# Order of TensorE's batch products and of the GATv2 score product in a graph network's softmax sweeps

## The chip, the cores and the metric

One NeuronCore of a Trainium2 chip runs the whole network in one launch. The time is that of the program on the device, in microseconds, as the median of several runs. Five engines work side by side, each through its own instruction stream and in order: TensorE (PE; its weight loads are shown apart as PEld), VectorE (DVE), ScalarE (ACT), GpSimd (POOL) and SyncE (SP). They meet only at semaphores: an instruction that waits holds up everything behind it on its engine.

## The reference, cut to what matters

A graph of 3125 nodes and 50000 edges (in the first two layers also a loop at each node) goes through four residual layers, each followed by a layer norm. The first three weigh their edges by a softmax over the edges that end in the same node:

```python
# layer 0, twice: GATv2 (2 heads of 64, then of 128 channels)
e = leaky_relu(xl[src] + xr[dst], 0.2)
logit = einsum('ehc,hc->eh', e, att)
a = exp(logit - segment_max(logit, dst)[dst])
out = segment_sum((a / segment_sum(a, dst)[dst])[:, :, None] * xl[src], dst) + b
# layer 1: GAT (8 heads), the logit is a sum of two node values
alpha = leaky_relu(alpha_l[src] + alpha_r[dst])
...
# layer 2, three times: HGT (8 heads), the logit is a product of rows
scores = sum(Q[dst] * kt, -1) / scale * mu[edge_type]
...
```

Layer 3 (GIN) only adds rows up and has no softmax.

## The kernel before, in words

Each of these passes is one call of `edge_pass(kind, ...)`. The sorted edges lie in 464 tiles of 128; two tiles are a group, eight groups a batch, and there are 29 batches, 232 groups. Each engine has a function `slot_fn(i, w)` that it calls once for each slot, w counting the slots of two batches; the loop over them is `slots`. A slot works on several groups at once, each at its own stage, by the lags in `LAG`: in slot s TensorE makes the *target products* of group s-2 (L1055, the node's own row spread to its edges; for GATv2 also L1058, which adds the gathered rows), VectorE makes the scores of group s-3, the rows of group s-14 are *weighed* (on VectorE at L1189, for GATv2 on ScalarE at L1155), TensorE adds the weighed rows of group s-15 up (the *sums*, L1099), and VectorE adds the sums of group s-16 to the nodes (L1286). GpSimd gathers the rows (L1015) into two batch buffers, each place as soon as its old rows have been weighed and their scores made. SP loads or stores the spreading matrices, released by the target products.

Once a batch, at fixed slots, the softmax is closed over tiles:

- slot 2 of the batch's eight (`LOGITS`): VectorE lays the batch's logits out;
- slot 3 (`TURN_LOGITS`, `IN_TILE`): TensorE transposes them (L1032); VectorE runs a maximum forth and back within each tile (the scans, L1225 and L1226) and puts the tiles' ends into columns, `spread_cols` (L1228 to L1231);
- slot 4 (`ACROSS`): TensorE spreads these columns over the lanes (L1064); VectorE takes the borders in (L1238), runs two more scans (L1242, L1244), subtracts the maxima (L1254), and at its slot's end makes `head_rhs` (L1297 to L1304); ScalarE takes the exponential (L1131), the *powers*;
- slot 5 (`POWERS`): TensorE spreads `head_rhs` (the scale product, L1069) and transposes the powers (L1080), once VectorE or ScalarE has weighed the last group of the batch before; VectorE scales at L1311;
- slot 6: ScalarE copies the transposed powers (L1137), and the weighing of this batch begins.

The order within a slot is written out by hand. TensorE before: transposed logits, turns of one-hot matrices (first pass of layer 0 only, L1038), target products, spread columns, scale product and powers, sums. VectorE before: score product of HGT (L1206), weighing, scans in the tile, scans across, score product of GATv2 (L1261) or scores of GAT (L1266) and HGT (L1269), adding to the nodes, GATv2's scores (L1289), `head_rhs`, L1311, logits. TensorE's target products wait until VectorE (for GATv2: ScalarE's ReLU, L1120) has read the PSUM bank two groups before; GATv2's score product waits for that ReLU. ScalarE makes the one-hot matrices for GAT and HGT (L871), which wait for the sums.

## Time and profile before

| what | us |
|---|---|
| median of 3 runs | 8779.47 |
| lowest and highest run | 8772.20, 8789.83 |
| the profiled execution | 8792.52 |
| its span, first to last instruction | 8790.7 |

The mean granted TensorE clock of the profiled execution is 0.826 of full speed. Over the whole span PE is busy 65%, DVE 55%, POOL 42% and ACT 32%. A row of the trace gives the start, the length, the engine, the line and the operation, and in brackets how long the engine had been idle before and what released it. "issue" is idle time in which the engine waited for nothing that the profile shows; "remote" is a release that the profile cannot place. A group's row gives its number of records, busy time and mean length, and after the second bar its idle time by releaser. An fp32 product appears as two records, and ends of TensorE's records are modelled.

### The profile page before, as it was taken

How to read it: one execution, taken by the hardware profiler on the slowest of the kernel's cores; microseconds unless marked ns; L12 is line 12 of the kernel's file. 1: busy time of each engine (PE TensorE's matmuls, PEld its weight loads, DVE VectorE, ACT ScalarE, POOL GpSimd, SP SyncE). 2: the span in 40 equal slices, each digit the busy share in tenths (PEclk: the TensorE clock that was granted, in tenths of full speed). 3: DMA queues.
4: the chain of work that ended last, by engine and by line, in shares of the span. 5: the costliest groups of instructions: out<-in, count | busy, mean ns of one | idle time of the engine just before them, and what ended most of it. 6: DMA issues, size and time to landing. Idle time of an engine off the chain costs nothing. (4 is left out here: it accounts for less than half of the span.)

```text
span 8790.7 us, 115062 instructions
## 1 busy us (share of the span) xinstructions
PE 5757.4 (65%) x25450; PEld 4564.0 (52%) x25451; DVE 4862.6 (55%) x13284; ACT 2772.5 (32%) x9159; POOL 3694.4 (42%) x3856
## 2 busy tenths in 40 slices
PE   2555456665888656765666687666796666755556
PEld 1444346664677445554445476455585454643345
DVE  7444235443666644544677765777765777752223
ACT  0111024443555434442333323333233333210015
POOL 0444435553565235551455501555303555246640
PEclk9999987877999856667788898888897888876678
DMA  1000123333455334452566623655414656213330
GB/s 26 2 2 2 18 74 109 107 104 86 141 159 149 83 91 117 117 113 87 171 179 180 177 66 100 181 175 176 125 66 151 180 174 181 68 43 91 91 73 15
DMA packets 453631, 933.98 MB, mean 106 GB/s; under 512 B 109900, under 2 KB 207110, under 8 KB 453126
## 3 DMA queue, kind: packets, MB, share of 16 engines
q0 software_dynamic: 209536, 582.56, 24.9%
q1 hardware_dynamic: 239520, 346.64, 12.3%
q10 hardware_dynamic: 4326, 2.03, 0.1%
q8 instruction: 86, 1.41, 0.1%
q14 instruction: 163, 1.34, 0.0%
HBM read 789.17 MB, written 141.76 MB: 106 GB/s over the span
## 5 line engine op out<-in xcount | busy, mean ns | idle before, releaser
L1099 PE MATMUL bank<-arena,onehots 128*128 128x264 f32 (+3 forms) x6496 | 2079.3, 456 | 548.4 <-issue 255.7
L1055 PE MATMUL bank<-arena,spreads 128*128 x5568 | 1645.8, 409 | 863.2 <-DVE raw L1269 407.6
L1015 POOL DMA_INDIRECT arena<-tab_l,slot_typed x1392 | 1321.1, 949 | 1280.9 <-DVE arena L1189 497.1
L1099 PEld LDWEIGHTS bank<-arena,onehots 128*128 128x128 f32 x6496 | 1393.0, 235 | 894.4 <-issue 404.8
L1055 PEld LDWEIGHTS bank<-arena,spreads 128*128 128x128 f32 x5568 | 1153.2, 235 | 1258.0 <-issue 1114.5
L1015 POOL DMA_INDIRECT arena<-tab_l,slot_src x928 | 892.5, 962 | 761.9 <-issue 258.5
L871 ACT ACTIVATE onehots<-iota_row,slot_loc 128x128 f32<-128x128 f32 x1856 | 639.9, 392 | 1574.0 <-remote 664.5
L1286 DVE TENSOR_TENSOR acc<-acc,bank 128x264 f32 (+3 forms) x1624 | 656.6, 404 | 616.9 <-remote 374.8
L1189 DVE TENSOR_TENSOR arena<-arena,bank 128x512 f32<-128x512 f32 x928 | 632.4, 682 | 473.7 <-remote 261.0
L1206 DVE TENSOR_TENSOR bank<-bank,arena 128x512 f32<-128x512 f32 x696 | 482.9, 694 | 356.5 <-remote 280.1
L1015 POOL DMA_INDIRECT arena<-tab_l0a,slot_src x464 | 451.2, 972 | 530.7 <-ACT arena L1155 166.7
L1015 POOL DMA_INDIRECT arena<-tab_l0b,slot_src x464 | 465.5, 1003 | 459.5 <-DVE raw L1289 128.3
L647 POOL DMA_INDIRECT rec_dram<-arena x417 | 408.6, 980 | 469.0 <-DVEq L580 315.9
L1155 ACT ACTIVATE arena<-arena,stats 128x64 f32<-128x64 f32 (+1 forms) x1856 | 538.9, 364 | 9.4 <-PE bank L1099 3.3
L1058 PE MATMUL bank<-arena,ident 128*128 128x128 f32 (+1 forms) x1856 | 506.5, 359 | 0.0
L1269 DVE TENSOR_REDUCE raw<-bank 128x16 f32<-128x512 f32 x696 | 476.3, 684 | 3.8
L2323 POOL TENSOR_TENSOR arena<-arena 128x2 f32<-128x2 f32 x104 | 72.1, 694 | 902.4 <-DVE arena L2372 902.4
L1120 ACT ACTIVATE arena<-bank 128x256 f32<-128x256 f32 (+1 forms) x464 | 226.1, 487 | 620.7 <-PE bank L1058 331.4
L875 ACT ACTIVATE onehots<-onehots 128x256 f32<-128x256 f32 x928 | 386.9, 417 | 29.3
L1058 PEld LDWEIGHTS bank<-arena,ident 128*128 128x128 f32 x1856 | 365.1, 220 | 28.6
L1261 DVE TENSOR_TENSOR arena<-arena,att 128x256 f32<-128x256 f32 (+1 forms) x464 | 257.1, 554 | 208.3 <-ACT arena L1120 155.7
L862 DVE TENSOR_TENSOR onehots<-iota_row,slot_loc 128x256 f32<-128x256 f32 x464 | 195.2, 423 | 309.9 <-remote 163.0
(376 smaller groups left out, 8296.3 us busy)
## 6 DMA issues: line engine op xcount, KB each, us to landing
spreads<-spread_dram SPq DMA_DIRECT2D x580, 256.0 KB
tab_l<-arena SPq DMA_DIRECT2D x150, 384.0 KB, 3.3
spread_dram<-spreads SPq DMA_DIRECT2D x116, 256.0 KB
onehot_dram<-onehots SPq DMA_DIRECT2D x58, 512.0 KB
onehots<-onehot_dram SPq DMA_DIRECT2D x58, 512.0 KB
arena<-tab_l,slot_typed POOLq DMA_INDIRECT x1392
arena<-tab_l,slot_src POOLq DMA_INDIRECT x928
arena<-tab_l0a,slot_src POOLq DMA_INDIRECT x464
```

What stands on the lines that cost most here:

```text
L647: pool.indirect_dma_start(out=rec_dram[:, :], out_offset=bass.IndirectOffsetOnAxis(ap=row, axis=0), in_=record, in_offset=None, bounds_che ...
L871: act.activation(onehots[:, x.a, t, :], iota_row[:, :], ACT.Abs, scale=-1.0, bias=loc[:, ds(BT * x.batch + t, 1)]).then_inc(S["distance"]. ...
L875: act.activation(both, both, ACT.Relu, scale=-1.0, bias=1.0).then_inc(S["oh_made"].sem, 1)
L1015: pool.indirect_dma_start(out=rows_sb[:, a, t, half:half + width], out_offset=None, in_=table[:, :], in_offset=bass.IndirectOffsetOnAxis(a ...
L1055: mm = pe.matmul(z[x.k % 2][:, t, 0:cw], spreads[:, x.k, t * P:t * P + P], qtab[:, block_no[w], 0:cw], start=True, stop=not gatv2)
L1058: mm = pe.matmul(z[x.k % 2][:, t, 0:cw], ident[:, :], rows_sb[:, x.a, GT * x.k + t, in0:in0 + cw], start=False, stop=True)
L1099: mm = pe.matmul(sums[x.k % 2], onehots[:, x.a, GT * x.k + t, :], rhs, start=t == 0, stop=t == GT - 1)
L1155: op = act.activation(wt[:, t, lanes, 0:C], rows_sb[:, x.a, GT * x.k + t, in0 + h * half:in0 + (h + 1) * half] .rearrange("p (r c) -> p r ...
L1189: dve.tensor_tensor(wt[:, :, :, 0:C], lane_split(src, C), p.unsqueeze(3).to_broadcast([P, GT, H, C]), ALU.mult)\
L1206: dve.tensor_tensor(pr, pr, src[:, :, 0:D], ALU.mult).then_inc(S["multiplied_rows"].sem, 1)
L1269: dve.tensor_reduce(r, lane_split(pr, C), AX, ALU.add).then_inc(S["raw_made"].sem, 1)
L1286: dve.tensor_tensor(av, av, sums[x.k % 2], ALU.add).then_inc(S["added_up"].sem, 1)
```

## The change

Three blocks of code move within their slot function; none is altered.

- TensorE spreads the batch's columns (L1064) directly behind the transposed logits, ahead of the turns and the target products of slot 4.
- TensorE's scale product and the powers' transposes (L1066 to L1080) go behind the sums of slot 5.
- VectorE's GATv2 score product (L1261) goes to the head of the slot's work, ahead of the scans within the tile and across.

```diff
--- before.py
+++ after.py
@@ -1030,6 +1030,11 @@
                             if needed(x.batch):
                                 pe.wait_ge(S["scale_in"].sem, S["scale_in"].at(x.batch))
                             pe.transpose(plt, logits[:, :], ident[:, :]).then_inc(S["logits_turned"].sem, 1)
+                        x = at_batch(i, w, ACROSS)
+                        if x and not gin:
+                            pe.wait_ge(S["cols_made"].sem, S["cols_made"].at(x.batch + 1))
+                            pe.matmul(pcols, same_head[:, :], spread_cols[:, :], start=True, stop=True)\
+                              .then_inc(S["cols_spread"].sem, 1)
                         x = Group(i, w, LAG["turn"])
                         if x.there and first:
                             pe.wait_ge(S["oh_made"].sem, S["oh_made"].at(x.g + 1))
@@ -1058,27 +1063,6 @@
                                     mm = pe.matmul(z[x.k % 2][:, t, 0:cw], ident[:, :],
                                                    rows_sb[:, x.a, GT * x.k + t, in0:in0 + cw], start=False, stop=True)
                             mm.then_inc(S["target_spread"].sem, 1)
-                        x = at_batch(i, w, ACROSS)
-                        if x and not gin:
-                            pe.wait_ge(S["cols_made"].sem, S["cols_made"].at(x.batch + 1))
-                            pe.matmul(pcols, same_head[:, :], spread_cols[:, :], start=True, stop=True)\
-                              .then_inc(S["cols_spread"].sem, 1)
-                        x = at_batch(i, w, POWERS)
-                        if x and not gin:
-                            pe.wait_ge(S["scale_rhs"].sem, S["scale_rhs"].at(x.batch + 1))
-                            pe.matmul(pscale, ones[:, :], head_rhs[:, :], start=True, stop=True)\
-                              .then_inc(S["scale_spread"].sem, 1)
-                            pe.wait_ge(S["powers_made"].sem, S["powers_made"].at(x.batch + 1))
-                            if gatv2:
-                                if needed(x.batch):
-                                    pe.wait_ge(S["powers_kept"].sem, S["powers_kept"].at(x.batch))
-                            else:
-                                if needed(BG * x.batch):
-                                    pe.wait_ge(S["weighted_made"].sem, S["weighted_made"].at(BG * x.batch))
-                            if gat:
-                                pe.transpose(PS[7][:, P:2 * P], final_max[:, :], ident[:, :])
-                            pe.transpose(PS[7][:, 0:P], powers[:, :], ident[:, :])\
-                              .then_inc(S["powers_turned"].sem, 1)
                         x = Group(i, w, LAG["add_up"])
                         if x.there:
                             if gin:
@@ -1099,6 +1083,22 @@
                                 mm = pe.matmul(sums[x.k % 2], onehots[:, x.a, GT * x.k + t, :], rhs,
                                                start=t == 0, stop=t == GT - 1)
                             mm.then_inc(S["summed"].sem, 1)
+                        x = at_batch(i, w, POWERS)
+                        if x and not gin:
+                            pe.wait_ge(S["scale_rhs"].sem, S["scale_rhs"].at(x.batch + 1))
+                            pe.matmul(pscale, ones[:, :], head_rhs[:, :], start=True, stop=True)\
+                              .then_inc(S["scale_spread"].sem, 1)
+                            pe.wait_ge(S["powers_made"].sem, S["powers_made"].at(x.batch + 1))
+                            if gatv2:
+                                if needed(x.batch):
+                                    pe.wait_ge(S["powers_kept"].sem, S["powers_kept"].at(x.batch))
+                            else:
+                                if needed(BG * x.batch):
+                                    pe.wait_ge(S["weighted_made"].sem, S["weighted_made"].at(BG * x.batch))
+                            if gat:
+                                pe.transpose(PS[7][:, P:2 * P], final_max[:, :], ident[:, :])
+                            pe.transpose(PS[7][:, 0:P], powers[:, :], ident[:, :])\
+                              .then_inc(S["powers_turned"].sem, 1)
 
                     slots(pe, slot_fn)
 
@@ -1199,6 +1199,12 @@
                         xl = Group(i, w, LAG["logit"])
                         pr = z[xl.k % 2][:, :, 0:cw]
                         src = rows_sb[:, xl.a, GT * xl.k:GT * xl.k + GT, :]
+                        if xl.there and gatv2:
+                            dve.wait_ge(S["activated"].sem, S["activated"].at(xl.g + 1))
+                            dve.tensor_tensor(score_terms(xl), score_terms(xl),
+                                              att[:, 0:cw].rearrange("p (r c) -> p r c", r=2).unsqueeze(1)
+                                              .to_broadcast([P, GT, 2, half]), ALU.mult)\
+                               .then_inc(S["multiplied_rows"].sem, 1)
                         if xl.there and not gin and not gatv2:
                             dve.wait_ge(S["target_spread"].sem, S["target_spread"].at(xl.g + 1))
                             dve.wait_ge(arrived[xl.a][xl.k].sem, arrived[xl.a][xl.k].at(32 * (xl.use + 1)))
@@ -1256,13 +1262,7 @@
 
                         r = raw[:, xl.a, 0:BT * (2 if gatv2 else H)].rearrange("p (t h) -> p t h", t=BT)
                         r = r[:, GT * xl.k:GT * xl.k + GT, :]
-                        if xl.there and gatv2:
-                            dve.wait_ge(S["activated"].sem, S["activated"].at(xl.g + 1))
-                            dve.tensor_tensor(score_terms(xl), score_terms(xl),
-                                              att[:, 0:cw].rearrange("p (r c) -> p r c", r=2).unsqueeze(1)
-                                              .to_broadcast([P, GT, 2, half]), ALU.mult)\
-                               .then_inc(S["multiplied_rows"].sem, 1)
-                        elif xl.there and gat:
+                        if xl.there and gat:
                             dve.tensor_tensor(r, pr, src[:, :, D:D + H], ALU.add).then_inc(S["raw_made"].sem, 1)
                         elif xl.there and hgt:
                             dve.wait_ge(S["multiplied_rows"].sem, S["multiplied_rows"].at(xl.g + 1))
```

## Rows read from the trace of the kernel before

**Rows 1.** Stretches: length, PE, PEld, DVE, ACT, POOL busy, clock, DMA share, GB/s

```profile
2165.00:3001.00 836.00, 694.82 (x2958) 565.04 (x2956) 506.21 (x1218) 452.22 (x1479) 458.84 (x457) 0.94 0.51 144
3157.00:3986.00 829.00, 559.71 (x2059) 441.46 (x2059) 404.84 (x1249) 331.62 (x1248) 445.03 (x464) 0.66 0.43 113
4215.00:5092.00 877.00, 584.49 (x2030) 428.33 (x2030) 647.79 (x1451) 297.72 (x1010) 439.34 (x463) 0.82 0.59 173
```

**Rows 2.** Timeline of one L2 batch, slots 4 to 6

```profile
4614.01 2.07 PE L1055 MATMUL bank<-arena,spreads 128*128 x4 [6.35 <-DVE raw L1269]
...
4616.49 0.19 DVE L1238 TENSOR_TENSOR carried<-bank,tile_border 128x33 f32<-128x33 f32 x1 [1.10 <-PE bank L1064]
...
4620.04 0.31 PE L1069 MATMUL bank<-head_rhs,ones 128*128 128x8 f32 x2
...
4621.49 1.13 PE L1099 MATMUL bank<-arena,onehots 128*128 128x264 f32 x4
...
4621.98 0.22 DVE L1311 TENSOR_SCALAR rescale<-bank,straddle 128x8 f32<-128x8 f32 x1
...
4624.09 0.69 DVE L1189 TENSOR_TENSOR arena<-arena,bank 128x512 f32<-128x512 f32 x1 [0.22 <-ACT stats L1137]
```

**Rows 3.** DVE's waits over the L2 sweeps: total us, times, longest us

```profile
DVE bank L1206 <- remote: 280.1, 60, 9.1
...
DVE arena L1189 <- remote: 95.3, 45, 4.5
...
DVE carried L1238 <- PE bank L1064: 82.1, 77, 2.1
...
DVE arena L1189 <- ACT stats L1137: 48.9, 77, 0.9
```

**Rows 4.** Two L2 batches, scan to scan, and two waits in the first

```profile
6945.62:6974.23 28.61, 21.72 (x72) 15.67 (x70) 22.21 (x50) 10.31 (x35) 15.17 (x16) 0.77 0.59 183
7184.40:7211.60 27.20, 18.76 (x72) 13.42 (x70) 22.26 (x51) 10.42 (x35) 14.40 (x16) 0.94 0.62 188
...
6953.16 0.69 DVE L1189 TENSOR_TENSOR arena<-arena,bank 128x512 f32<-128x512 f32 x1 [0.84 <-ACT stats L1137]
...
6973.20 0.19 DVE L1238 TENSOR_TENSOR carried<-bank,tile_border 128x33 f32<-128x33 f32 x1 [0.88 <-PE bank L1064]
```

**Rows 5.** L1: timeline of slot 5, and one of DVE's waits in the sweep

```profile
3452.10 1.02 PE L1055 MATMUL bank<-arena,spreads 128*128 x4 [0.45 <-DVE raw L1266]
...
3452.99 0.59 PE L1069 MATMUL bank<-head_rhs,ones 128*128 128x8 f32 x2
...
3454.02 0.22 DVE L1311 TENSOR_SCALAR rescale<-bank,straddle 128x8 f32<-128x8 f32 x1
...
3454.22 2.02 PE L1099 MATMUL bank<-arena,onehots 128*128 128x272 f32 x4
...
DVE acc L1286 <- PE bank L1099: 53.6, 28, 2.3
```

**Rows 6.** Layer 0: PE's waits (L0a, L0b), DVE's (L0a), one L0b batch

```profile
PE bank L1069 <- DVE head_rhs L1304: 64.7, 18, 6.3
PE bank L1069 <- DVE head_rhs L1304: 40.0, 22, 5.4
...
DVE onehots L862 <- remote: 163.0, 56, 5.0
...
DVE carried L1238 <- remote: 49.7, 13, 5.2
...
L1261 DVE TENSOR_TENSOR arena<-arena,att 128x256 f32<-128x256 f32 x232 | 97.3, 419 | 43.0 <-ACT arena L1120 29.9 <-issue 12.9
...
2651.73 0.59 PE L1055 MATMUL bank<-arena,spreads 128*128 x2
...
2653.46 0.30 PE L1064 MATMUL bank<-spread_cols,same_head 128*128 128x33 f32 x2
...
2657.99 0.39 PE L1069 MATMUL bank<-head_rhs,ones 128*128 128x8 f32 x2 [1.52 <-DVE head_rhs L1304]
```

## The prediction

> **What bounds the kernel now.** I began with the busy times by stretch, since the change touches only the six softmax sweeps [rows 1]: layer 0 twice (L0a, L0b), layer 1 (L1), layer 2 three times (L2; the two sweeps not shown are alike). No engine is full. VectorE works 648 of 877 us in L2, TensorE 695 of 836 in L0b, and in L1 nothing is over 68%. So the sweeps are chains of waits, and the question is which wait ends last in a batch of eight slots.
>
> Next I read one L2 batch in order of time [rows 2]. VectorE makes the batch's columns (L1231), reduces the slot's scores (L1269), and needs the columns back, spread over the lanes (L1238), a slot later. TensorE is idle by then, but its order is against it: the target products L1055 stand ahead, they wait for L1269, take 2.07 us at the 1.2 GHz level, and only then comes the spreading product L1064. VectorE idles 1.10 us. From there on it has no gap of note until L1189 waits 0.22 us for ScalarE's copy of the powers. ScalarE is late because its one-hots wait for the sums L1099, and these stood behind the powers' transposes. Over the three L2 sweeps the two waits come to 82.1 and 48.9 us [rows 3].
>
> A third wait is larger: 280.1 and 95.3 us at L1206 and L1189, in 105 pieces over 87 batches, ended by something that the profile cannot place ("remote") [rows 3]. I have no cause for it. The question is whether it eats what the chain gives up. Two batches, scan to scan, speak against that [rows 4]: with VectorE busy for 22.2 us in both, one lasts 28.61 us, with 0.88 us waited at L1238 and 0.84 for the powers, the other, with next to none of either, 27.20. Its clock was also higher (0.94 against 0.77), which is why its columns came in time; still the time saved there was kept.
>
> **The change, part by part.** It removes no instruction and adds none, and moves no DMA: SP's and POOL's programs stay, and only what they wait for (target products; weights and scores) shifts.
>
> *Spread columns first.* At the head of slot ACROSS TensorE now waits for L1231; queued behind are the slot's turns (L0a), target products and sums, and ScalarE's copies wait for those. In L2 and L1 that holds nothing up, as the target products need raw scores which VectorE makes after L1231. In L2 the spreading product can start by 4614.01 at the latest, where the target products do, and VectorE comes for it at 15.39 (4616.49 less 1.10), 1.4 us later; a short product fits even at the slow level. The wait goes: 82 us. The bound below is nothing, if the unplaced wait eats it.
>
> *Powers behind the sums.* The sums need weights of the slot before, which are there in L2, so they fill the time until the transposes may run. L1099 ends earlier, ScalarE follows, and the 48.9 us go. The price: the scale product L1069 now follows the sums, and VectorE waits for it at L1311. In [rows 2] VectorE gets there 1.63 us after L1069 ends; the sums take 1.13 us, so nothing is lost. With target products of 2.07 us and sums slowed alike, about 1.0 us would be. Bounds: 0 and 87 us over 87 batches; as TensorE ran at full level in that slot, I take 0.2 us each, 17 us. L2 in all: 82 + 49 - 17 = 114 us.
>
> *L1.* VectorE is half idle [rows 1], and TensorE has no gap of note from 3452.10 through the sums [rows 5], so an earlier L1286 mostly spends time that VectorE had to spare. What counts is the 0.45 us that TensorE waited for L1266, whose scores come earlier with L1238: 0.45 x 29 = 13 us. Bounds: the whole wait at L1286, 54 us; or a loss, for VectorE reaches L1311 0.44 us after L1069 ends, and sums of 2.02 us now stand between: 1.6 x 29 = 46 us.
>
> *L0b.* TensorE is nearly full and waits 40.0 us for head_rhs, 22 times, 1.8 us each [rows 6]. In the batch shown L1064 runs at 2653.46 behind target products begun at 2651.73, so the columns could be spread 1.7 us earlier, and the 1.52 us wait would go whole. The score product, moved ahead, fills VectorE's waits for columns and leaves the stretch between scans and head_rhs. But weights come from ScalarE, after the exponential, so the sums are ready hardly before head_rhs; and a score product whose ReLU is late now holds the scans. I take 25 of the 40 us; bounds 40 gained and 15 lost (0.5 us x 29 at L1311).
>
> *L0a.* TensorE waits 64.7 us for head_rhs in 18 batches, 3.6 us each, and VectorE 49.7 us at L1238 without a placed cause [rows 6]. The score product, 0.42 us, stands ahead of scans that had their data: 29 x 0.42 = 12 us lost, and turns and target products can now be held by the columns. Against it I put 1.1 us a batch in 18 batches, a third of the wait, 20 us. Net gain 8; bounds 65 gained, 30 lost.
>
> **Sum:** 114 + 13 + 25 + 8 = 160 us. The profiled execution took 8792.5 us (span 8790.7, the rest around it), which gives 8632.5; it lies 13.0 us above the median of the runs, 8779.5, and the same sum from there gives 8619.5. I say 8620. The runs spread over 0.2%, about 18 us, which is about what can be told from no change.
>
> **The rivals.**
> *Taken back in L2* (0.17). The unplaced wait lengthens by what the chain gives up. For it: it occurs in nearly every batch, after the chain. Against it: [rows 4]. L1, L0b and L0a remain: 8780 - 46 = 8734.
> *A faster clock* (0.11). After an idle stretch the target products take 2.07 us, the sums of the next slot run at the full level again [rows 2], and L1 has a mean of 0.66 [rows 1]. If work in the former waits keeps the clock up, L1's sums fall from 2.02 us towards the 1.13 of L2 and its target products from 1.02 by half, 1.4 us a slot; for two slots a batch 29 x 2.8 = 81 us more: 8540. The Trainium skill, "TensorE: Matmul & The Clock Gate", Part 1, says that the array is throttled by default and activity releases it; by that rule this would be the likely case, 8540. The trace agrees that slow products follow idle time, but the waits filled here are short beside the gaps of 3 us and more that stay.
> *Nothing measurable* (0.09). The batch's length is set elsewhere, by the gathers or the unplaced wait, in all sweeps: 8780.
> *A second late release, slower* (0.13). L0a, where TensorE has more products queued between its waits, shows 56 unplaced waits at its one-hots, two a batch of 2.9 us [rows 6]; L2 has 1.2 a batch, 3.6 us each [rows 3]. With more products queued L2 might come to a second one in every batch, 87 x 3.6 = 313 us. It outweighs the 160 us from one batch in two; in two of three it costs 209, and the time is 49 us over: 8829. Against it: the change adds no such release.
>
> **How the numbers follow.** Forecast 0.50, taken back 0.17, clock 0.11, nothing 0.09, late release 0.13. Faster: 0.50 + 0.17 + 0.11 = 0.78; the same 0.09; slower 0.13. The forecast alone runs from 8560 to 8690 (L0 and L1 nearer their gains, or L1311 in full). The range takes in taken-back, most of the clock's case and no change, 8530 to 8790, and leaves out the slower case and the clock's far end, some 0.18.
>
> **What would show it.** In the changed profile L1238's wait in L2 should be near 0 (from 82.1), the powers' wait at L1189 too (from 48.9), L1311's below 20, and each L2 stretch about 38 us shorter; L0b's wait at L1069 should fall to a third, with a wait for ScalarE's weights ahead of the sums in its place; L0a about as long as now. I am wrong if those waits go and the L2 stretches stay, with longer unplaced waits at L1206 and L1189 (taken back, or a second release if they are more); if L1311 waits 1 us in most batches; or if TensorE idles ahead of L1064 for more than some 30 us in L0a and L0b.

## The result, and the profile after

The changed kernel took 8612.9 us (median of 8 runs, 8575.1 to 8622.8) beside 8793.3 us for the kernel before in the same group of runs (8 runs, 8772.2 to 8803.5): a ratio of 0.9791, interval 0.9774 to 0.9809, or 180 us less. The forecast was 8620, the range 8530 to 8790. The profiled execution took 8606.8 us, its span 8605.0. The gain was forecast as 160 us and came to 180. That the two times lie only 7 us apart is partly luck: the kernel before took 8793.3 us in this group, and the forecast had started from 8779.5. The terms of the sum came out less well than the sum, and most of what follows is about that.

First the stretches of the changed kernel (length; busy time of TensorE, its weight loads, VectorE, ScalarE, GpSimd; granted clock, DMA share, GB/s): L0b, L1 and the first L2 sweep, as in [rows 1].

```profile
2150.00:2985.00 835.00, 691.90 (x2941) 559.85 (x2940) 506.18 (x1216) 450.78 (x1478) 446.74 (x454) 0.93 0.52 143
3140.00:3945.00 805.00, 615.18 (x2059) 486.38 (x2059) 405.43 (x1252) 332.17 (x1248) 444.14 (x464) 0.60 0.44 116
4170.00:5004.00 834.00, 571.44 (x2030) 409.12 (x2030) 643.31 (x1451) 301.97 (x1015) 438.66 (x464) 0.85 0.62 183
```

L2 is 43 us shorter with the same work on VectorE, L1 24 us shorter, L0b as long as before. In L1 TensorE is busy for 55 us more than in [rows 1] although it does the same products, and its clock has fallen from 0.66 to 0.60. L2's rose from 0.82 to 0.85.

Next one L2 batch in order of time, to be held against [rows 2]. In the changed code L1036 spreads the columns, L1060 is the target products, L1244 VectorE's use of the columns, L1083 the sums, L1089 the scale product, L1212 the product of rows and targets.

```profile
4574.80 0.22 DVE L1237 TENSOR_SCALAR spread_cols<-lane_mask,arena 128x16 f32<-128x16 f32 x1
...
4575.07 0.63 PE L1036 MATMUL bank<-spread_cols,same_head 128*128 128x33 f32 x2 [5.88 <-issue]
...
4575.76 2.07 PE L1060 MATMUL bank<-arena,spreads 128*128 x4
...
4576.47 0.67 DVE L1189 TENSOR_TENSOR arena<-arena,bank 128x512 f32<-128x512 f32 x1
4577.06 0.18 DVE L1244 TENSOR_TENSOR carried<-bank,tile_border 128x33 f32<-128x33 f32 x1
...
4582.47 0.28 PE L1089 MATMUL bank<-head_rhs,ones 128*128 128x8 f32 x2
...
4582.90 0.23 DVE L1311 TENSOR_SCALAR rescale<-bank,straddle 128x8 f32<-128x8 f32 x1 [0.28 <-PE bank L1089]
...
4584.76 0.68 DVE L1189 TENSOR_TENSOR arena<-arena,bank 128x512 f32<-128x512 f32 x1
```

The spreading product starts 0.05 us after the last column is written, and is done before VectorE comes for it, 1.4 us later. Neither L1244 nor the weights L1189 waits any more. In their place stands 0.28 us at L1311, behind the scale product. VectorE's waits over the three L2 sweeps (total us, times, longest), against [rows 3]:

```profile
DVE bank L1212 <- remote: 358.0, 77, 9.1
...
DVE arena L1189 <- remote: 67.0, 43, 4.8
...
DVE rescale L1311 <- PE bank L1089: 11.9, 21, 1.2
```

L1238's 82.1 us and the powers' 48.9 us are not in the list any more; the unplaced waits have gone from 375 to 425 us. And TensorE's waits in L0b, against [rows 6]:

```profile
PE bank L1083 <- ACT arena L1161: 45.5, 20, 5.0
PE bank L1083 <- ACT arena L1155: 43.9, 25, 3.8
...
PE bank L1036 <- DVE spread_cols L1237: 8.4, 5, 4.1
```

The 40.0 us for head_rhs are gone, but the sums now wait 89.4 us for ScalarE's weights.

### The profile page after: what moved, and what is told of

Read it like the earlier page. It is cut to its first block and busy times, and to the rows that moved or that the text cites. A ratio compares the mean times of both kernels' runs of the same rounds, so it can differ in the third digit from the quotient of the medians.

```text
span 8605.0 us, 115062 instructions
## 1 busy us (share of the span) xinstructions
PE 5752.4 (67%) x25450; PEld 4528.9 (53%) x25451; DVE 4845.3 (56%) x13284; ACT 2776.6 (32%) x9159; POOL 3678.6 (43%) x3856
## 5 line engine op out<-in xcount | busy, mean ns | idle before, releaser
L1083 PE MATMUL bank<-arena,onehots 128*128 128x264 f32 (+3 forms) x6496 | 2074.5, 456 | 635.7 <-issue 276.4
L1060 PE MATMUL bank<-arena,spreads 128*128 x5568 | 1635.7, 406 | 457.9 <-issue 205.9
L1083 PEld LDWEIGHTS bank<-arena,onehots 128*128 128x128 f32 x6496 | 1406.2, 235 | 1011.7 <-issue 451.3
L1060 PEld LDWEIGHTS bank<-arena,spreads 128*128 128x128 f32 x5568 | 1119.4, 234 | 827.8 <-issue 719.7
L1286 DVE TENSOR_TENSOR acc<-acc,bank 128x264 f32 (+3 forms) x1624 | 655.8, 404 | 534.4 <-remote 348.2
L1189 DVE TENSOR_TENSOR arena<-arena,bank 128x512 f32<-128x512 f32 x928 | 631.2, 681 | 385.3 <-remote 191.0
L1212 DVE TENSOR_TENSOR bank<-bank,arena 128x512 f32<-128x512 f32 x696 | 483.0, 694 | 409.1 <-remote 358.0
L1036 PE MATMUL bank<-spread_cols,same_head 128*128 128x33 f32 x348 | 90.1, 349 | 460.1 <-DVE spread_cols L1237 263.6
```

The lines of the kernel that those rows point to most:

```text
L1060: mm = pe.matmul(z[x.k % 2][:, t, 0:cw], spreads[:, x.k, t * P:t * P + P], qtab[:, block_no[w], 0:cw], start=True, stop=not gatv2)
L1083: mm = pe.matmul(sums[x.k % 2], onehots[:, x.a, GT * x.k + t, :], rhs, start=t == 0, stop=t == GT - 1)
L1189: dve.tensor_tensor(wt[:, :, :, 0:C], lane_split(src, C), p.unsqueeze(3).to_broadcast([P, GT, H, C]), ALU.mult)\
L1212: dve.tensor_tensor(pr, pr, src[:, :, 0:D], ALU.mult).then_inc(S["multiplied_rows"].sem, 1)
L1286: dve.tensor_tensor(av, av, sums[x.k % 2], ALU.add).then_inc(S["added_up"].sem, 1)
```

## The experiments

I compare sweeps by the mean time of a batch: the start of the last scan across lanes less that of the first, over 28. These rows (count, least, median and most ns, first and last start) are the scans of the first L2 sweep in e5, the kernel before, and in e9, the changed one:

```profile
L1244 DVE TENSOR_TENSOR_SCAN seg_max<-bars,carry,arena x29: 482/484/519, 4227.5 to 5042.5; 128x128 f32<-128x128 f32 x29
```

```profile
L1250 DVE TENSOR_TENSOR_SCAN seg_max<-bars,carry,arena x29: 483/484/485, 4185.3 to 4952.8; 128x128 f32<-128x128 f32 x29
```

That is 815.0 / 28 = 29.11 and 767.5 / 28 = 27.41 us. All runs worked out so (us a batch, one execution each; the ratio is to the kernel before in the same group, 8717 to 8720 us):

| run | L0a | L0b | L1 | L2, three sweeps | ratio, interval |
|---|---|---|---|---|---|
| e5 before | 28.61 | 26.96 | 27.37 | 29.11, 29.05, 28.88 | 1 |
| e1 columns only | 28.05 | 27.17 | 26.60 | 27.63, 27.61, 27.75 | 0.9864 (0.9848 to 0.9879) |
| e2 powers only | 28.04 | 27.39 | 26.04 | 29.05, 29.00, 29.15 | 0.9976 (0.9964 to 0.9989) |
| e6 both, no product | 27.98 | 27.41 | 26.08 | 27.43, 27.29, 27.39 | 0.9807 (0.9794 to 0.9820) |
| e9 whole change | 28.00 | 27.33 | 26.03 | 27.41, 27.43, 27.27 | 0.9803 (0.9789 to 0.9817) |
| e3 | 28.23 | 27.33 | 25.80 | 27.35, 27.36, 27.45 | 0.9793 (0.9776 to 0.9810) |
| e4 | 28.13 | 27.80 | 26.21 | 27.37, 27.31, 27.36 | 0.9805 (0.9791 to 0.9818) |
| e10 | 28.01 | 27.21 | 26.10 | 27.19, 27.35, 27.32 | 0.9795 (0.9779 to 0.9810) |
| e11 | 27.91 | 27.48 | 26.04 | 27.40, 27.37, 27.35 | 0.9817 (0.9799 to 0.9835) |
| e7 few gathers | 27.94 | 27.17 | 26.18 | 27.15, 27.00, 27.12 | one run |
| e8 few matrix loads | 28.33 | 27.30 | 25.96 | 27.35, 27.36, 27.26 | one run |
| e12 no gathers in L2 | 28.03 | 27.35 | 26.35 | 22.09, 22.40, 22.36 | one run |

How far single executions scatter is seen where the code is the same: 0.2 us a batch in L2 and 0.4 in L1 (e3, e4, e9), the latter 11 us a sweep. The kernel before took 29.14 us a batch in L0a and 27.49 in L0b on the first chip, and 28.61 and 26.96 in e5 on another, so there the scatter is 0.5 us, 15 us a sweep.

**e1, one part alone: the columns.** In the kernel before, the spreading product moves to the head of the slot, nothing else.

```diff
+                        x = at_batch(i, w, ACROSS)
+                        if x and not gin:
+                            pe.wait_ge(S["cols_made"].sem, S["cols_made"].at(x.batch + 1))
+                            pe.matmul(pcols, same_head[:, :], spread_cols[:, :], start=True, stop=True)\
+                              .then_inc(S["cols_spread"].sem, 1)
                         x = Group(i, w, LAG["turn"])
...
-                        x = at_batch(i, w, ACROSS)
...
```

> The kernel before with one part of the change: the spreading product of the columns stands first in its slot; the powers and the GATv2 score product stay where they were. The whole change took 180 us off: by the mean time from scan to scan, 138 in the three L2 sweeps, 25 in L1, 38 in the two L0a sweeps and nothing in L0b. Theory (two waits in L2 that add up): L1238's wait of 82 us goes, part of the powers' wait of 49 goes with it because the scans come earlier; L2 gives 80 to 100 us, L1 10 to 25, and L0b, where TensorE's wait for head_rhs falls and the sums aren't held, 10 to 25; in all 110 to 150 us. Rival 1 (one chain: the powers are late only because the columns are): all of L2's 138 us come, and with them 160 to 190 in all. Rival 2 (the powers behind the sums carry the gain, the columns' wait turns into other waiting): L2 gives under 40 us.

**e2, one part alone: the powers.** In the kernel before, the step at POWERS moves behind the sums.

```diff
-                        x = at_batch(i, w, POWERS)
...
                             mm.then_inc(S["summed"].sem, 1)
+                        x = at_batch(i, w, POWERS)
...
```

> The kernel before with one part of the change: the powers' step (scale product and transposes) stands behind the sums. Theory (two waits that add up): the powers' wait of 49 us in L2 goes and L1238's stays, L2 gives 40 to 60 us; in L1 about nothing; in L0b and L0a the sums wait for ScalarE's weights, which stand behind the exponential, so nothing to 20 us slower there; in all 20 to 60 us faster. Rival 1 (one chain, the columns carry all): L2 the same within 15 us, in all no gain or a loss of up to 20. Rival 2 (the powers carry the gain): L2 gives over 100 us.

Two slips in these texts: L0a is one sweep and not two (the text of e5 mends it), and e5's profiled execution took 8744.7 us, 27 more than the median of the kernel before beside it, so differences from e5 may be that much too large in sum.

The columns alone shortened L2 by (1.48 + 1.44 + 1.13) x 28 = 113 us, the powers alone by nothing (5 us longer). Both together (e6) gave 138, so the powers are worth 25 us, but only behind the columns. The ratios of whole runs say the same: 119 us for the columns, 21 for the powers, 168 for both. VectorE's waits over L2 in e5, in e1 and in e2, and then three rows of one slot of e2, show why:

```profile
DVE bank L1206 <- remote: 204.3, 56, 8.4
...
DVE arena L1189 <- remote: 114.8, 55, 4.4
...
DVE carried L1238 <- PE bank L1064: 79.5, 73, 2.1
DVE arena L1189 <- ACT stats L1137: 52.8, 80, 0.9
```

```profile
DVE arena L1189 <- ACT stats L1137: 19.1, 75, 0.8
```

```profile
DVE carried L1238 <- PE bank L1064: 86.3, 77, 2.1
...
DVE rescale L1311 <- PE bank L1089: 64.9, 58, 1.2
```

```profile
4720.40 2.07 PE L1055 MATMUL bank<-arena,spreads 128*128 x4 [0.81 <-DVE raw L1269]
...
4722.26 1.97 PE L1083 MATMUL bank<-arena,onehots 128*128 128x264 f32 x4
...
4724.61 0.23 DVE L1311 TENSOR_SCALAR rescale<-bank,straddle 128x8 f32<-128x8 f32 x1 [1.22 <-PE bank L1089]
```

In e1 the columns' wait of 79.5 us goes, and with scans a microsecond earlier the powers' wait falls from 52.8 to 19.1 us by itself, 113 us in all. In e2 the powers' wait goes, and 64.9 us at L1311 take its place. These stand where TensorE is slow. In 56 of the 84 slots of this kind the granted clock at the target products is 0.5 (the 1.2 GHz level), target products and sums take 2.07 and 1.97 us as in the rows above, and the waits at L1311 come to 62.8 us. In 27 slots the clock is full, they take 1.13 and 1.05 us, and VectorE does not wait at all. With the columns first (e9) only 16 of the slots begin at the half level, and the wait is 10 us (11.9 above). So neither of the theories stood as written: the waits do not simply add up, and the columns do not carry everything.

**e3 and e4, against the sums' wait in layer 0.** e3 puts the powers' step back ahead of the sums where the layer is GATv2 (L0a, L0b). e4 leaves the changed order on TensorE and moves ScalarE's exponential of the slot behind its weights there. First e3's edit, then e4's.

```diff
+                        x = at_batch(i, w, POWERS)
+                        if x and not gin and gatv2:
...
                         x = Group(i, w, LAG["add_up"])
...
                         x = at_batch(i, w, POWERS)
-                        if x and not gin:
+                        if x and not gin and not gatv2:
```

```diff
-                        if x:
+                        if x and not gatv2:
                             act.wait_ge(S["shifted_made"].sem, S["shifted_made"].at(x.batch + 1))
...
+                        x = at_batch(i, w, ACROSS)
+                        if x and gatv2:
...
                         x = at_batch(i, w, LAG["weigh"])
                         if x:
                             act.wait_ge(S["scale_in"].sem, S["scale_in"].at(x.batch + 1))
```

> The changed kernel, but in the GATv2 sweeps (L0a, L0b) the powers' step stands ahead of the sums as in the kernel before; L1 and L2 as in the changed kernel. Theory (in L0b the powers' move cost what the columns' move gave, since the sums that now come first wait for ScalarE's weights, 89 us in L0b and 147 in L0a): L0b is 10 to 25 us shorter than in the changed kernel (period under 27.0 us a batch), L0a 0 to 10 shorter for each sweep, in all 10 to 45 us faster than the changed kernel. Rival (the weights come late by ScalarE's own order, the exponential ahead of them, whatever TensorE does first): the sums' wait for ScalarE stays at 80 us or more in L0b and the time is within 10 us of the changed kernel's. Second rival (the move did help in L0a, where it carries the 19 us of each sweep): L0a gets 10 to 20 us longer a sweep.

> The changed kernel, with one move on ScalarE in the GATv2 sweeps: in the slot of the scans the exponential of the powers stands behind that slot's weights and scores' ReLU and not ahead of the weights, so that the weights no longer wait for the scans. Theory (the sums' wait for ScalarE in L0a and L0b is that order): TensorE's wait at the sums falls from 89 us in L0b to under 30 and from 147 in L0a to under 50; what that frees on TensorE shortens L0b by 15 to 40 us and each L0a by 10 to 40, 35 to 120 us less than the changed kernel. Rival 1 (the exponential is then late itself, and the transposes and VectorE's weights of the next slot wait for it): the wait moves to the transposes, the time is within 15 us of the changed kernel's or longer. Rival 2 (L0b is bound by TensorE's work, 695 of 836 us, and by the unplaced releases, not by this wait): waits fall, the stretch stays within 5 us.

Both theories fell. TensorE's waits in L0b were these: e5 before, then e4.

```profile
PE bank L1069 <- DVE head_rhs L1304: 51.0, 28, 5.1
PE bank L1099 <- ACT arena L1155: 22.6, 17, 2.8
...
PE bank L1099 <- ACT arena L1161: 7.5, 7, 1.5
```

```profile
PE bank L1083 <- ACT arena L1161: 53.8, 23, 4.4
PE bank L1083 <- ACT arena L1155: 28.6, 16, 3.1
```

81.1 us before, 82.4 in e4; in e3 the sums waited 55.8 us for ScalarE, with smaller waits beside it, and the period was the changed kernel's. L0b lay at 27.2 to 27.8 us in every order tried, none below e5 (26.96) and none clear of the kernel before on the first chip (27.49). In e5 and e4 the wait changed its place and its name, not its size.

**e5, e6, e9: both kernels again, and the third part.** e5 and e9 are the two kernels unchanged, each on a chip of its own; e6, on the chip of e5, is the changed kernel with the GATv2 score product where it was.

```diff
-                        if xl.there and gatv2:
-                            dve.wait_ge(S["activated"].sem, S["activated"].at(xl.g + 1))
...
-                        if xl.there and gat:
+                        if xl.there and gatv2:
+                            dve.wait_ge(S["activated"].sem, S["activated"].at(xl.g + 1))
...
+                        elif xl.there and gat:
                             dve.tensor_tensor(r, pr, src[:, :, D:D + H], ALU.add).then_inc(S["raw_made"].sem, 1)
```

> The kernel before, unchanged, for its sweeps on the chip of this group of runs. (My earlier expectations counted L0a twice: it is one sweep, and the change took 19 us off it, 0 off L0b, 25 off L1 and 138 off the three L2 sweeps.) If single executions were all alike, the periods would be 29.1 us a batch in L0a, 27.5 in L0b, 27.2 in L1, 29.1 in L2. L2 should come within 0.15 of that; L0a, L0b and L1, where the first four experiments lay close together whatever the edit (28.0 to 28.2, 27.2 to 27.8, 25.8 to 26.6), may come out up to 1 us lower, and then the part of the gain that I read in L0a was the execution and not the edit.

> The changed kernel without the GATv2 score product's move: columns first and powers behind the sums, the product behind the scans as before. It gives that move's part as the difference from the whole change (0.979). Theory (in L0a and L0b VectorE has time to spare, 271 of 770 us idle in L0b, and the move only shifts where it idles): ratio 0.978 to 0.981, L0a and L0b within 0.3 us a batch of the changed kernel. Rival (the product's move carries what columns and powers alone, 0.9864 and 0.9976, leave unexplained): ratio 0.983 to 0.986, with L0b 0.5 us a batch longer.

> The changed kernel, unchanged, beside the next three on one chip. From the first result (0.979) and the runs with a part of it: ratio 0.977 to 0.981, L2 27.3 to 27.5 us a batch, L1 25.8 to 26.3, L0a 28.0 to 28.4, L0b 27.2 to 27.6 (before, on the chip of the second group: 29.0, 27.4, 28.6, 27.0). Theory: L0b's gain isn't there at all, its period is no lower than before. Rival: L0b's 27.2 to 27.8 so far is scatter between executions and it comes to 26.5 or less.

The product's move is worth nothing that can be told: 0.9807 without it, 0.9803 with it, L0a and L0b the same within 0.1 us a batch. From e5 to e9 the sweeps changed by: L0a -17 us, L0b +10, L1 -38, L2 -138, in sum -182. From e5 to e6, on one chip, it was -18, +13, -36 and -138, in sum -179. On the first chip it was -19, 0, -25 and -138, again -182.

**e10 and e11, what L1 hangs on.** e10 parts the step in L1 and L2: scale product ahead of the sums, transposes behind (and e3's order in layer 0). e11 puts five products, whose result is overwritten, ahead of TensorE's wait for the scores in L1.

```diff
+                        x = at_batch(i, w, POWERS)
+                        if x and not gin and not gatv2:
+                            pe.wait_ge(S["scale_rhs"].sem, S["scale_rhs"].at(x.batch + 1))
+                            pe.matmul(pscale, ones[:, :], head_rhs[:, :], start=True, stop=True)\
+                              .then_inc(S["scale_spread"].sem, 1)
                         x = Group(i, w, LAG["add_up"])
...
```

```diff
                         x = at_batch(i, w, TURN_LOGITS)
+                        if x and gat:
+                            for _ in range(5):
+                                pe.matmul(pcols, same_head[:, :], ident[:, 0:33], start=True, stop=True)
                         if x and not gin:
```

> The changed kernel with the powers' step parted: in L1 and L2 the scale product stands ahead of the sums again and only the transposes behind them; in L0a and L0b the whole step stands ahead of the sums as before. In the changed kernel VectorE waits for the scale product behind the sums 40 to 60 us in L1 and 10 us in the three L2 sweeps. Theory (these waits are on the path): they go to under 5 us, L1 gets 10 to 40 us shorter, L2 0 to 10, 10 to 45 us in all against the changed kernel. Rival 1 (VectorE has that time to spare in L1, 330 of 725 us idle): waits go, the time is within 10 us of the changed kernel's. Rival 2 (a sums' start later by the scale product and its wait for head_rhs costs more): 5 to 25 us slower than the changed kernel.

> The changed kernel, with five more products of 33 columns (their result is overwritten by the next spreading product) on TensorE ahead of its wait for the batch's scores, in L1 alone. In L1 the powers' move took 80 us of idle time off TensorE, but its mean granted clock fell from 0.66 to 0.61, a matmul of the sums rose from 557 to 628 ns, and 60 of the 80 us came back as longer products. Theory (the gap of 2 to 4 us ahead of the scores' turn drops the clock, and the products behind it pay): with the gap filled the clock in L1 rises to 0.70 or more, the sums' mean falls under 540 ns, and L1 is 20 to 60 us shorter (24 to 25.3 us a batch). Rival (the clock falls elsewhere in the batch; the five products, 1.5 us at the full and 3 us at the half level, only stand in the way): clock within 0.03 of 0.61, L1 the same or up to 40 us longer.

L1 between first and last scan, in e5 (before), e9 (changed), e10 and e11, columns as in the stretches above:

```profile
3163.80:3930.20 766.40, 545.09 (x1968) 427.28 (x1968) 382.02 (x1198) 313.20 (x1185) 414.08 (x432) 0.65 0.44 113
```

```profile
3162.80:3891.70 728.90, 580.04 (x1968) 461.94 (x1968) 382.77 (x1198) 314.16 (x1185) 413.59 (x432) 0.62 0.46 119
```

```profile
3147.10:3878.00 730.90, 540.86 (x1968) 430.91 (x1968) 381.07 (x1199) 316.56 (x1185) 415.69 (x432) 0.66 0.46 119
```

```profile
3159.40:3888.60 729.20, 613.61 (x2248) 501.65 (x2248) 383.09 (x1198) 314.52 (x1185) 413.79 (x432) 0.61 0.47 119
```

e9, e10 and e11 are equally long within 2 us, with TensorE busy for 580, 541 and 614 us. e10 got the higher clock back and spent it on idling; e11 filled 34 us of idle time, and the clock stayed where it was, as its rival had it. So in the changed kernel neither the clock nor the wait at L1311 sets L1's length, as far as one execution of each can tell (11 us). VectorE's waits in L1, e9 and then e10, where L1207 is the weights and L1329 the rescale:

```profile
DVE arena L1189 <- remote: 118.3, 28, 7.0
...
DVE rescale L1311 <- remote: 27.6, 7, 4.9
DVE rescale L1311 <- PE bank L1089: 25.9, 18, 2.0
```

```profile
DVE arena L1207 <- remote: 176.4, 40, 7.4
...
DVE rescale L1329 <- remote: 12.9, 4, 3.9
```

e10 took 41 us off the rescale's wait and 47 off the weights' wait for the sums (109.3 to 62.1). The unplaced wait at the weights took 58 more, and new waits at the accumulation most of the rest. As a whole, e10 (0.9795) can't be told from the changed kernel (0.9803), which is its first rival: no version here beats it.

**e7, e8, e12: the unplaced waits.** e7 leaves out seven eighths of the gathered rows from the third batch on in L0b and L2, e8 the loads of the transposed one-hots after the first eight there, e12 every gather from the third batch on in L2.

```diff
+                        lanes = 16 if s >= 2 and not gin and not gat and not first else P
...
-                                out=rows_sb[:, a, t, half:half + width], out_offset=None, in_=table[:, :],
+                                out=rows_sb[0:lanes, a, t, half:half + width], out_offset=None, in_=table[:, :],
```

```diff
+                        if j >= 8 and not gat:
+                            sp.sem_inc(spread_moved[j % 4].sem, 16)
+                            return
                         sp.dma_start(near, far).then_inc(spread_moved[j % 4].sem, 16)
```

```diff
                         a, use = s % 2, s // 2
+                        if hgt and use:
+                            continue
...
-                            dve.wait_ge(arrived[xl.a][xl.k].sem, arrived[xl.a][xl.k].at(32 * (xl.use + 1)))
+                            dve.wait_ge(arrived[xl.a][xl.k].sem, arrived[xl.a][xl.k].at(32 if hgt else 32 * (xl.use + 1)))
...
```

> The changed kernel, with the gathers of GpSimd cut to 16 of 128 rows from the third batch on in L0b and in the L2 sweeps (it leaves out the other rows; as many instructions, an eighth of the rows moved); L1 and L0a whole. In the changed kernel's L2 sweeps the releases that the profile cannot place cost VectorE 425 us in 120 pieces, and where both VectorE and ScalarE are held, they are let go 3.0 to 3.3 us after the last gather was issued. Theory G (the row transfers hold the releases up, or the load of matrices that TensorE needs): the unplaced waits in L2 fall under 120 us for the three sweeps, each L2 sweep is 70 to 130 us shorter (period under 25 us), and in L0b TensorE's wait for ScalarE falls from 89 to under 40 us. Rival S (they belong to SyncE's loads of the one-hot transposes, 256 KB each): no change here beyond 20 us a sweep, and all of it in the run without those loads. Rival 3 (they are TensorE's own): unchanged in both.

> The changed kernel, without SyncE's loads of the transposed one-hots after the first eight of a sweep, in L0b and the L2 sweeps (it leaves those loads out and uses the first ones again; the counts are raised without a transfer). Rival S (TensorE's target products of a new batch wait for these loads, which queue behind the gathers, and the releases that can't be placed are those products'): unplaced waits in L2 fall under 120 us for three sweeps and each sweep is 70 to 130 us shorter. Theory G without the loads (the gathers' own landing): the unplaced waits stay over 300 us. Rival 3: unchanged.

> The changed kernel, with no gather at all from the third batch on in the L2 sweeps (it leaves out those rows and works on the first two batches' again; GpSimd issues nothing there). Cutting the rows to an eighth left the unplaced waits at 345 us of 330, so the transfers' size isn't it; but with few rows as with all the releases come at a fixed time after GpSimd's last gather (2.9 to 3.1 us whole, 3.3 and 3.9 cut). Theory (the releases follow GpSimd's issuing or its completion, not the data's size): without it the unplaced waits in L2 fall under 60 us for three sweeps and the period under 25.5 us. Rival (they belong to TensorE's own stream and only coincide): over 200 us stay, the period stays above 26.5.

Neither the rows' size nor the matrix loads are it: L2's period fell by 0.28 us in e7 and by nothing that can be told in e8, and of the 404 us of unplaced waits in e9 there were 390 left in e7 and 353 in e8. In e7's L0b the sums still waited 88 us for ScalarE. Without gathers it is different: L2 lost 5 us a batch more. VectorE's waits over L2 in e7 and in e8, then the first L2 sweep of e12 as a stretch, and all that VectorE waits for there:

```profile
DVE bank L1213 <- remote: 229.5, 53, 9.1
DVE arena L1190 <- remote: 160.7, 48, 5.0
```

```profile
DVE bank L1215 <- remote: 267.2, 62, 8.4
...
DVE arena L1192 <- remote: 85.4, 42, 5.1
```

```profile
4187.50:4805.90 618.40, 477.33 (x1941) 344.92 (x1941) 602.70 (x1392) 286.27 (x963) 0.00 (x0) 0.99 0.16 46
```

```profile
DVE acc L1282 <- issue: 4.4, 13, 0.4
DVE rescale L1313 <- PE bank L1091: 1.4, 2, 0.8
```

With no gathers VectorE works 602.7 of 618.4 us. All that L2 waits for in the changed kernel is tied to them. How it looks in the timeline of the changed kernel, just ahead of the batch shown first:

```profile
4565.18 1.05 PE L1083 MATMUL bank<-arena,onehots 128*128 128x264 f32 x4
...
4569.21 0.95 POOL L1015 DMA_INDIRECT arena<-tab_l,slot_typed  x1 [0.30 <-issue]
4572.39 0.70 DVE L1212 TENSOR_TENSOR bank<-bank,arena 128x512 f32<-128x512 f32 x1 [5.42 <-remote]
4572.48 0.69 ACT L871 ACTIVATE onehots<-iota_row,slot_loc 128x128 f32<-128x128 f32 x2 [6.67 <-remote]
```

VectorE and ScalarE go on together, 3.2 us after GpSimd began the last gather of a burst. In e9's first L2 sweep there are 28 such pauses, in which both engines stood still for over 1 us and went on within 0.3 us of each other. 24 of them ended 2.9 to 3.1 us after the start of the last gather, the other four after 1.0 to 1.1 us. In e8 it was 20 of 28; in e7 20 of 28 ended after 3.3 or 3.8 to 3.9 us; in the profile of the first result 14 of 24 after 3.0 to 3.3 us and the others sooner. The gather's row took 946 ns with all rows and 839 with an eighth of them, while the DMA share fell from 0.64 to 0.20. The Trainium skill, "Perfetto Trace Analysis", under "DMA Instruction — SWDGE (GPSIMD)", says that the profiler ends such a row with the writing of descriptors, not with the data's arrival; the trace agrees with that.

The pauses are not waits for the rows' landing, though. The traces keep the updates of the semaphores, and by these both engines wait for TensorE. Each of the 119 unplaced waits of VectorE in e9's L2 sweeps ends within 0.2 us of an update by TensorE, and this update comes 1.5 to 8.4 us after the row of the product that makes it. Around the rows above, two target products, the transposed logits and two sums end between 4565.35 and 4569.20 by their own rows, and the updates of all five come between 4572.26 and 4572.51. The last landing recorded for the rows that L1212 needs is at 4563.74. In e9's first L2 sweep 140 of TensorE's 424 recorded updates came over 1 us after their rows, and none of VectorE's, ScalarE's or GpSimd's did; in e12's, none of TensorE's 555. So the word that a product is done comes late, in this kernel only while GpSimd gathers. Why that is stays open, and so does whether the products themselves end late, as the ends of TensorE's records are modelled.

## Why the prediction was right, and where it was not

**L2, the bound: right; its term, 114 us, was 138.** The wait chain columns, scores, powers was what ended last, and most of what it gave up was kept. The step that missed is the adding up of 82 + 49 - 17. The two waits are not independent: the columns alone brought 113 (82 forecast), the powers none alone and 25 behind the columns (49 forecast), and the price at L1311 is 12 us, or 65 with the columns late (17 forecast, bounds 0 and 87). What decides on that price is what the bounds had named, the level of TensorE's clock in that slot. A second part of the 24 us was in no term. Over the three sweeps, first to last scan, VectorE idled 118 us less and was busy for 20 us less (2437.0 and 1847.2 us in e5, 2299.2 and 1827.7 in e9), at the same mean duration of each instruction. The rows show where that is from: above, L1189 runs from 4576.47 to 4577.14 and L1244 starts at 4577.06, before it ends, as it could not do behind a wait. At 0.1 us for each of the two waits, that is 0.2 us a batch, by estimate 17 us over 84 intervals.

**L1: 13 us forecast, 25 and 38 measured.** The step that missed is "what counts is the 0.45 us that TensorE waited", which was too small; the other bound, the whole 54 us of L1286, is nearer. In e9 the waits at L1286 (56.5 us in e5) and for the columns (22.1) are gone and the powers' wait is 8.9 (26.3); 53.5 us at L1311 came in, which is the loss I had bounded at 46. e2 suggests that the powers' move is the part that counts most here (37 us alone, the columns 22, both 36, each good to 11 us).

**L0b: 25 us forecast, nothing gained on the first chip and 10 to 13 us lost against e5, which is within the scatter. This step failed.** I wrote that the sums would be "ready hardly before head_rhs" and still took 25 of 40 us. In fact TensorE waited 95.4 us before (40.0 for head_rhs, 55.4 for the weights) and 89.4 for the weights after, and none of the orders tried in e3, e4 and e6 shortens L0b by more than the scatter. Of the 34 waits of over 1 us ahead of the sums, 28 (72.4 of 85.4 us) come behind a ReLU of ScalarE that itself was let go late, by an update of TensorE over 0.5 us after its product's row. So most of the wait that I took for one of order has a late update of TensorE ahead of it here too. That they would go without gathers was shown in L2 alone.

**L0a: 8 us forecast, 17 to 19 measured**; each of e1 and e2 has all of it. The loss put down to the score product didn't show: e6 and e9 agree within 0.02 us a batch. The runs with an edit scatter by 0.4 us a batch here, 12 us a sweep, and the kernel before by 0.5 from chip to chip, so a gain is likely, but neither its size nor its parts can be told.

**The rivals.** *Taken back in L2* hardly happened. The unplaced waits grew by 50 us on the first chip and by 85 from e5 to e9 (319.1 to 403.8 us), but waits with a placed cause shrank beside them. All waits of VectorE at its product and its weights, those for the powers apart, are 414 us before and 420 after between the first and last scans of the three sweeps, and 399 in e5 and 413 in e9. I had only two batches to hold against this rival [rows 4], and they were right. *A faster clock* came in L2 (0.82 to 0.85) and not in L1 (0.66 to 0.60), where I had priced it. By the rule of the Trainium skill, "TensorE: Matmul & The Clock Gate", Part 1, that activity releases the throttle, the time would have been 8540. The trace agrees in L2; in L1 it does not, where TensorE did the products of e5 (1968 records) in 37 us less in e9, and more of them (2248) in e11, at a lower mean clock. *A second late release* didn't come: 120 unplaced pieces after, 105 before. *Nothing measurable* is excluded by the interval.

## What to carry to other kernels

Two waits in a row on one chain need not be two terms of a sum: ask what the second one does when the first alone goes, and the other way round, and try each part alone, since one of them may be worth nothing without the other. A wait that moves from one releaser to another at the same size probably belongs to something that none of the reorderings touches; look for what is late ahead of all of them before changing the order again. When waits that the profile cannot place outweigh those that it can, read the updates of the semaphores that the waiting engine names, and leave out one source of work at a time: here that showed 5 us a batch that none of the orders tried had reached.

## What the runs showed of the hardware

While GpSimd gathered, TensorE's semaphores were raised late: in e9's L2 sweeps VectorE was let go by updates 1.5 to 8.4 us after the product's row, and in the first of these sweeps 140 of 424 recorded updates came over 1 us late. VectorE's, ScalarE's and GpSimd's own updates did not, and without gathers (e12) none of TensorE's 555 did. Most pauses that held VectorE and ScalarE at once (24 of 28) ended 2.9 to 3.1 us after the start of GpSimd's last gather, in e8 with few of SyncE's matrix loads 20 of 28; with an eighth of the rows 20 of 28 ended after 3.3 or 3.8 to 3.9 us.

In L1 TensorE's mean clock was 0.65 with 545 us of 766 busy (e5), 0.62 with 580 of 729 for the same products (e9), and 0.61 with 614 when more products filled a part of the gap (e11); a matmul of the sums took 566, 621 and 623 ns, so a part of the longer busy time is the lower clock itself. The lower clock cost L1 nothing that can be told: e10, with a clock of 0.66, took 730.9 us beside the 728.9 of e9.
